# Moving a group's attention products behind the projection chunk of their step, and its inverse-sum copy into the next step

## The diff under test

TensorE puts `products` of a group behind the projection chunk of the same step, instead of ahead of it. ScalarE's `copy_rcp` of that group moves from the end of that step to the next step, behind the probability copy and ahead of the exponentials. VectorE's list, with `scale_out` in the step after the products, stays as it is, and so do all waits.

```diff
@@ ScalarE, body
                     copy_probt(*b.head(s - 2))
                     if s % HG == 2:
                         spread_inverses(*b.group(s // HG - 1))
+                    if s % HG == 0:
+                        copy_rcp(*b.group(s // HG - 2))
                     exponentials(b, s)
-                    if s % HG == 3:
-                        copy_rcp(*b.group(s // HG - 1))
                     if s in (6, 8):
                         copy_v(b + 1, (s - 6) // 2)
@@ TensorE, body
                     score(*b.head(s + 1))
                     transpose_probs(*b.head(s - 2))
-                    if s % HG == HG - 1:
-                        products(*b.group(s // HG - 1))
                     if s < 4:
                         project_across("q", b + 1, s // 2, s % 2)
...
                     else:
                         project_across("k", b + 2, s // 2 - 6, s % 2)
+                    if s % HG == HG - 1:
+                        products(*b.group(s // HG - 1))
```

## The program it belongs to

```python
def reference(x, ctx_1024, mask_BxS2_if1, g_xattn, g_ffn, ...):
    # attention: q from layernorm(x), k and v from ctx
    q = apply_rope((Q @ Wq.T).reshape(b, s, N_HEADS, HEAD_DIM))
    k = apply_rope((K @ Wk.T).reshape(b, s, N_HEADS, HEAD_DIM))
    v = (V @ Wv.T).reshape(b, s, N_HEADS, HEAD_DIM)
    scores = jnp.einsum('bnhd,bmhd->bhnm', q, k) / jnp.sqrt(HEAD_DIM)
    # padding mask and causal mask set scores to -inf
    attn = jax.nn.softmax(scores, axis=-1)
    out = jnp.einsum('bhnm,bmhd->bnhd', attn, v).reshape(b, s, d) @ Wo.T + bo
    x = x + jnp.tanh(g_xattn[0]) * out
    # feed-forward: h = silu(gate(x)) * up(x), with int8-like weights scaled by 1/127
    x = x + jnp.tanh(g_ffn[0]) * ffn(layernorm(x))
    return x
```

## Baseline

| | before |
|---|---|
| median of three runs | 2422.27 us (2421.96 to 2422.55) |
| profiled execution, its own time / span | 2420.72 us / 2418.9 us |
| TensorE matmul busy, share of the span | 2331.7 us, 96% |
| VectorE busy / ScalarE busy / GpSimd busy | 60% / 48% / 35% |
| mean granted TensorE clock | 0.989 |
| TensorE's listed waits for other engines' work, 300 to 1250 us | 13.9 us in total |
| VectorE's waits for the inverse-sum copy at L457, 300 to 1250 us | 49.8 us, 57 times out of 104 |
| TensorE's "issue" gaps at the products' lines, 300 to 1250 us | 39.6 us, 210 times |
| statistics of one half row of x (L510, VectorE) | 0.69 us |
| one rope product (L530, VectorE) | 0.68 to 0.69 us |
| mask of one head, two instructions and their accumulators (L578, VectorE) | 0.63 us, 600.76 to 601.39 us |
| residual on GpSimd (L356), 597.88 to 600.28 us | 2.40 us |

### Its profile

One profiled execution on the slowest core, in us unless ns is written; L12 is line 12 of the kernel. 1 busy time (PEld: TensorE's weight loads), 2 busy tenths in 40 slices (PEclk: granted clock), 3 DMA queues, 4 the chain that ended last, 5 costly groups with the idle time before them and its releaser, 6 DMA issues. The chain is left out here.

```text
span 2418.9 us, 51286 instructions
## 1 busy us (share of the span) xinstructions
PE 2331.7 (96%) x17786; PEld 2099.4 (87%) x17786; DVE 1458.7 (60%) x4641; ACT 1158.7 (48%) x3819; POOL 853.9 (35%) x838
## 2 busy tenths in 40 slices
PE   4999999999999999999958999999999999999999
PEld 4888888888888888888747999999999999999998
DVE  3667677776666666676637555555555555555554
ACT  2666666666676676666736222222222222222222
POOL 5767767767667667677410000000000000000000
PEclk9999999999999999999979999999999999999999
DMA  5887788887888887888823100010011000100100
GB/s 156 143 156 144 142 155 142 145 157 142 149 153 142 149 147 141 156 140 148 125 90 116 36 36 22 33 36 36 18 36 36 31 23 36 36 27 27 36 36 18
DMA packets 97411, 223.52 MB, mean 92 GB/s; under 512 B 16512, under 2 KB 21120, under 8 KB 96640
## 3 DMA queue, kind: packets, MB, share of 16 engines
q1 hardware_dynamic: 97152, 220.20, 45.6%
HBM read 85.92 MB, written 33.55 MB: 49 GB/s over the span
## 5 line engine op out<-in xcount | busy, mean ns | idle before, releaser
L958 ACT ACTIVATE th<-gu_ps 128x256 f32<-128x256 f32 x384 | 148.0, 385 | 766.1 <-PE gu_ps L1142 766.1
L1142 PE MATMUL gu_ps<-ffn_xt_hi,ffn_hi 128*128 128x256 f32 x3072 | 500.0, 285 | 8.6 <-issue 5.2
L1142 PE MATMUL gu_ps<-ffn_xt_lo,ffn_hi 128*128 128x256 f32 x3072 | 493.0, 283 | 0.0
L1142 PEld LDWEIGHTS gu_ps<-ffn_xt_hi,ffn_hi 128*128 128x128 f32 x3072 | 444.1, 190 | 39.3 <-issue 9.6
L408 ACT ACTIVATE prob<-prob,neg_max 128x128 f32<-128x128 f32 (+1 forms) x1024 | 452.5, 445 | 20.5 <-DVE neg_max L578 20.3
L1052 DVE SCALAR_TENSOR_TENSOR silu<-th,gu_ps 128x256 f32<-128x256 f32 x384 | 161.8, 421 | 493.0 <-ACT th L958 493.0
L1142 PEld LDWEIGHTS gu_ps<-ffn_xt_lo,ffn_hi 128*128 128x128 f32 x3072 | 423.7, 191 | 0.0
L938 POOL TENSOR_TENSOR ffn_rstd<-ffn_var_eps,ffn_minus_half 128x2 f32<-128x2 f32 x32 | 22.7, 709 | 1094.1 <-DVE ffn_var_eps L1034 1094.1
L423 ACT ACTIVATE probt<-probt_ps 128x384 f32<-128x384 f32 x384 | 188.8, 492 | 350.9 <-PE probt_ps L767 348.9
L578 DVE CUSTOM_DVE_ANT_0 prob<-score_ps,mask_sb 128x128 f32<-128x128 f32 (+1 forms) x1024 | 319.6, 349 | 21.5 <-PE score_ps L752 21.2
L1154 PE MATMUL down_ps<-ffn_hi,hid_lo 128*128 128x512 f32 x768 | 304.7, 397 | 0.0
(11 more groups left out here) (103 smaller groups left out, 5131.9 us busy)
## 6 DMA issues: line engine op xcount, KB each, us to landing
k_stack<-kt_hi SPq DMA_DIRECT2D x256, 128.0 KB, 4.2
q_stack<-qt_hi SPq DMA_DIRECT2D x256, 128.0 KB, 6.0
ctx_raw<-in_ctx_t SPq DMA_DIRECT2D x32, 512.0 KB, 5.6
x_raw<-in_x SPq DMA_DIRECT2D x32, 512.0 KB, 6.7
k_stack<-kt_lo SPq DMA_DIRECT2D x128, 128.0 KB, 4.6
q_stack<-qt_lo SPq DMA_DIRECT2D x128, 128.0 KB, 6.8
x_res<-in_x SPq DMA_DIRECT2D x32, 512.0 KB, 7.0
x_scratch<-x_res SPq DMA_DIRECT2D x32, 512.0 KB, 3.1
```

The costliest lines, as they stand in the source:

```text
L958: nc.scalar.activation(th[:, k % 2, :], gu_ps[k % 3][:, 0:S], ACT.Tanh, scale=0.5 * DEQ).then_inc(tanh_done, 1)
L1142: last = nc.tensor.matmul(gu_ps[k % 3][:, w * S:(w + 1) * S], weights[:, k, w, i * P:(i + 1) * P], xt[:, b.c, i, :], start=(n == 0), stop= ...
```

## Timing with the edit

Slower: a run takes 0.75% more time than it did.

| | before | after |
|---|---|---|
| median | 2422.11 us (2419.07 to 2422.55, 4 runs) | 2439.62 us (2436.39 to 2440.03, 4 runs) |
| ratio of after to before | | 1.0075, 95% interval 1.0060 to 1.0089 |
| profiled execution, its own time / span | 2420.72 / 2418.9 us | 2440.03 / 2438.2 us |
| mean granted TensorE clock | 0.989 | 0.986 |
| VectorE's wait for the inverse-sum copy, 300 to 1250 us | 49.8 us, 57 times | 262.1 us, 100 times |

The kernel became slower by 0.75%, 17.5 us. The same instructions run (51,286 in both). These are lines of the page of after: busy time of each engine, then groups with busy time, mean ns, and the idle time of the engine just before them with what ended it.

A forecast was written before the change was run, and what follows sets the result against it. The prediction took TensorE to bound the attention phase. Its terms, 2422 + 22 (VectorE's order) + 9 - 6 (TensorE's list), gave 2447 us; it predicted 2444 us, range 2412 to 2476, with 0.70 for slower by over 0.2%.

The forecast's parts named there:

- VectorE's order: The inverse-sum copy waits for the next step's probability copy, delaying VectorE: 0.7 us per batch, 22 us over 32 batches.
- TensorE's list: TensorE's instruction order in the attention phase: no work removed, 9 us added and 6 us taken back.
- one more change between float32 and rounded matmuls per group: Float32 products now stand between two runs of rounded matmuls on TensorE: about 0.07 us more each, 9 us in all.
- the gap ahead of the products: TensorE's 0.17 us gap, 128 times, may hide behind the chunk: 22 us at most, 6 us counted as saved.
- Step 12: VectorE's mask of head 13 ends at about 610.9, its scores wanted at 610.68: TensorE stands about 0.3 us.
- Step 0: Step with two rope products, taken to be like step 12: TensorE stands about 0.3 us.
- Step 8: VectorE's rounding of the context starts later but still ends just after GpSimd's residual: 0.1 us counted.
- The alternative of 1.6 us per batch: If step 8's rounding needs 2.7 us by itself, it loses 1.6 us per batch; time goes towards 2490 us.
- Step 4: Step said to have slack for VectorE's delay; no loss counted.

## Looking back

### Why the prediction was right

The main cause of the 17.5 us is VectorE's order. The change puts ScalarE's copy of a group's inverse sums behind the next step's probability copy; VectorE waits for it ahead of the group's scaling, and the masks that follow in its list are too late: mostly for TensorE's scores, in some batches also for ScalarE's exponentials and the copy of v behind them. Moving that copy alone, with the products left where they were, took 2437.67 us against 2419.96 us, a ratio of 1.0071 (1.0051 to 1.0092); the whole change has 1.0075. With the whole change in place and only VectorE's scaling moved behind the next step's mask, the loss was gone as far as can be told: 2422.14 us, 1.0008 (0.9998 to 1.0017).

The Trainium skill, PSUM — Partial Sum Buffer, section Engine vs sequencer instructions, calls the queues of ScalarE, VectorE and GpSimd strict FIFO, first in, first out. The trace agrees: with the scaling's inputs missing VectorE stood 2.36 us in front of it.

- *The time, 2444 us, with 2412 to 2476.* Measured 2439.62 us; the way was right, the size somewhat too large. The terms added up to 2447 us; the prediction does not say why it took 3 us off.
- *TensorE's list: 9 us for one more change between float32 and rounded matmuls per group, 6 us back from the gap ahead of the products.* Both terms measured about nothing. The gap, listed as 0.17 us, was 0.09 us before and 0.10 after beyond the pace of the matmuls ahead of it. The interval of 0.31 us, from which the 9 us were worked out, starts early: the chunk's first matmul starts 0.03 us after a transpose where transposes are 0.11 apart, so its 0.08 us more make up for the 0.08 less. After, the scores behind the products have that early start as well, and over 28 batches the products' steps show 8.89 us less and the steps behind them 8.88 more. The products moved, with the copy left in its old place, took 2421.82 us against 2419.96, a ratio of 1.0008 (0.9998 to 1.0017), no loss that can be told from none.
- *Step 12: mask of head 13 about 0.3 us too late.* The right mask in the right step, but mis-sized: steps 13 and 14 lost 0.18 us per batch, most often 0.15. The reckoning put the mask's end 0.2 to 0.3 us behind the wanted start; measured, the scores began only 0.06 us late and lost another 0.09 us between their two matmuls.
- *Step 0 like step 12, 0.3 us.* It measured 0.12 us: there the mask came just as the scores wanted it, and only the delay of 0.09 us between the two score matmuls remained in most batches.
- *Step 8: 0.1 us, since the rounding of the context had stood behind GpSimd's residual and would not lengthen.* It did not lengthen, and steps 9 and 10 lost 0.13 us per batch. That the size fits is luck in part: 0.1 us was not worked out, and the loss comes from six of 28 batches, two of them with over 1 us. The rounding fell from a mean of 2.06 us before to 0.94 us, with 0.68 us in most batches, where no residual was under way or it was about to end. The Trainium skill, SBUF — State Buffer, section Who interferes with whom, says that VectorE in a mode of two ports and GpSimd exclude each other for whole instructions; the trace agrees, with 2.32 us for a rounding that ended 0.55 us after a GpSimd instruction begun before it. The alternative of 1.6 us per batch, for a rounding that needs 2.7 us by itself, fell.
- *Step 4 has slack.* For the scores it had, but not for the mask of head 6 in 11 of 28 batches: that mask held up ScalarE's exponentials, with them the copy of v, and so TensorE's transposes of x. Steps 5 and 6 lost 0.08 us per batch on the mean, all of it in these 11. With the copy back in its old place, or with the scaling behind the next mask, step 6 stayed at 2.73 to 2.74 us in batches 3 to 29.
- *No term: the ends.* The first three batches and the last lost 4.35 us together. 1.6 us of that fell where the granted clock stood at 0.5 for 6.8 us, against 3.4 us before. With the scaling moved behind the next mask it stood so for 6.8 us as well, and 1.5 us were lost there, so this part is not shown to come from VectorE's order. What else was lost at the ends stays open.

The term that was mis-sized most is VectorE's order in steps 0 and 12: 0.6 us per batch in the forecast, 0.30 measured in the four steps 1, 2, 13 and 14. The losses that the prediction did not list, 2.26 us in steps 5 and 6 and 4.35 us at the ends, gave part of it back. That the forecast, 22 us above before, came close to 17.5 is in this part luck; the way and the main wait were right.

### What to carry to other kernels

When an instruction is moved later on one engine, look at what stands behind its consumer in the consumer's queue, not at the consumer alone: here the scaling could move a whole step on at no loss that can be told (2422.14 us against 2419.96), and the mask behind it had no room. A wait costs by where it stands: in that run the copy was as late as in the changed kernel, but no urgent mask stood behind the wait. And a copy should be queued by when its input is ready; here the products' results lay ready, and the copy stood in line behind another tile's.

### What the runs showed that was not expected

How long VectorE waited said little about what it cost. With the products moved alone, VectorE waited 189.5 us for the copy between 300 and 1250 us, against 49.8 us before, at no loss that can be told; with the whole change it waited 262.1 us, and the kernel took 17.5 us more. The mask of head 13 had 1.71 us to spare before, 0.91 us with the products moved alone, and none with the whole change.

The list of TensorE's waits understates such a loss. Between 173 and 1216 us, which are batches 3 to 30, it puts 3.5 us in 4 waits of the score matmuls down to late masks in the changed kernel, while the starts show 11.9 us in steps 1, 2, 9, 10, 13 and 14 of these batches. A delay of 0.06 us lies within the modelled end of the matmul before, and the 0.09 us that follow, since the weight load no longer runs ahead, look like a longer matmul (0.39 us for 0.28).
